# A two-layer attention and expert kernel: the last key unit, the query stretch, the routing input and the last two attention tiles in another order

## What was changed

The last key unit is projected before the outputs of the last expert group, and multiplied and combined there. The rotary products get four pairs of buffers in place of two. The second residual add and norm are done in halves; the second half is scaled on ScalarE. The query units and value tiles stand in another order. The router takes the raw rows of a tile: the mean is folded into its weights (`wr`), and the row's inverse deviation multiplies the logits afterwards; `row_norm` is gone. The tokens are ranked in four rounds (3, 3, 1 and 1 tiles) where there were three (4, 3, 1). For tiles 6 and 7 half of the diagonal copy, and for tile 7 half of the attended copy, moves to VectorE, and the output projections are cut into two halves of four chunks. The core of the diff:

```diff
+        turning = ((r3, 6144), (r3, 4096), (r2, 8192), (r2, 10240))
+        rc = [w[:, n:n + 1024].rearrange("p (o n) -> p o n", o=2) for w, n in turning]
+        rs = [w[:, n + 1024:n + 2048].rearrange("p (o n) -> p o n", o=2) for w, n in turning]
...
-            return (6, 4, 2, 0, 6, 4, 6, 4)[unit - 2 * HG]
+            return (6, 4, 2, 0, 6, 4, 4, 6)[unit - 2 * HG]
+
+        def turning_of(unit):
+
+            return unit % 4 if unit >= 2 * HG else 0
...
+            return 3 if t in (5, 6) else 6
...
+            rotate(2 * HG - 1, to_keys)
             inverse_root(2)
-            rotate(2 * HG - 1, to_keys)
...
             shift(0)
+            rotate(3 * HG + 1, to_queries)
+            shift(1)
             rotate(3 * HG + 2, to_queries)
-            shift(1)
             rotate(3 * HG + 3, to_queries)
...
-            scatter(0, 0, 4)
+            scatter(0, 0, 3)
+            scatter(1, 3, 2)
             row_inverse_root(NT - 1)
-            scatter(1, 4, 3)
-            scatter(2, 7, 1)
+            scatter(1, 5, 1)
+            scatter(2, 6, 1)
+            scatter(3, 7, 1)
...
-            copy_norm(1)
+            act.wait_ge(xnT_made, 3)
+            nc.scalar.copy(xnT[:, 0:512], ps[:, 4]).then_inc(xnT_ready, 1)
+            act.wait_ge(shiftn_ready, 3)
+            scale_and_shift(1).then_inc(xn_ready, 1)
+            act.wait_ge(xnT_made, 4)
+            nc.scalar.copy(xnT[:, 512:1024], ps[:, 5]).then_inc(xnT_ready, 1)
...
+            def copy_attended(t, halves):
+                act.wait_ge(o1T_made, t + 1)
+                if t == 6:
+                    act.wait_ge(rot_done, 4 * HG)
+                for u in range(halves):
...
-            for t in range(NT):
-                if t + 1 < NT:
-                    exponents(t + 1)
-                diagonal(t)
+            for t in range(NT - 2):
+                exponents(t + 1)
+                diagonal(t, 2)
                 if t >= 1:
                     copy_residual(t - 1)
                 if t >= 2:
-                    copy_row_norm(t - 2)
-                act.wait_ge(o1T_made, t + 1)
-                for u in range(2):
-                    nc.scalar.copy(o1T[:, :, 64 * u:64 * u + 64], ps[:, 6 + u].rearrange("p (c m) -> p c m", m=64)).then_inc(o1T_ready, 1)
-                if t == NT - 1:
-                    copy_row_norm(NT - 2)
-                    copy_residual(NT - 1)
-                    copy_row_norm(NT - 1)
+                    copy_turned_rows(t - 2)
+                if t == NT - 3:
+                    exponents(NT - 1)
+                copy_attended(t, 2)
+            diagonal(6, 1)
+            copy_attended(6, 2)
+            diagonal(7, 1)
+            copy_residual(5)
+            copy_turned_rows(4)
+            copy_attended(7, 1)
+            copy_turned_rows(5)
+            copy_residual(6)
+            copy_turned_rows(6)
+            copy_residual(7)
+            copy_turned_rows(7)
...
+                if unit >= 2 * HG + 3:
+                    dve.wait_ge(rot_done, unit - 3)
+                elif unit >= 2 * HG:
+                    dve.wait_ge(rot_done, 2 * HG)
...
+                if h == 1:
+                    rotary(2 * HG - 1)
...
-            link(nc.vector.tensor_tensor(x[:].rearrange("p (a j d) -> p j a d", a=2, j=4),
-                                         x[:].rearrange("p (a j d) -> p j a d", a=2, j=4),
-                                         ps[:, 4:8, 0:256].rearrange("p j (a d) -> p j a d", a=2), ALU.add))
-
-
-            moments(0)
+            for h in range(2):
+                new = x[:, 512 * h:512 * h + 512].rearrange("p (j d) -> p j d", j=4)
+                link(nc.vector.tensor_tensor(new, new, ps[:, 4:8, D * h:D * h + D], ALU.add))
+                if h == 0:
+                    moments(0)
+            nc.vector.scalar_tensor_tensor(wr, ps[:, 4, 2 * D:2 * D + E1], -CD / D, cols[:, COL_WR:COL_WR + E1], ALU.mult, ALU.add).then_inc(wr_ready, 1)
+            apply_norm(0).then_inc(xn_ready, 1)
             moments(1)
-            apply_norm(0).then_inc(xn_ready, 1)
-            apply_norm(1).then_inc(xn_ready, 1)
-            dve.wait_ge(sort_in, 16)
-            nc.vector.tensor_copy(tri[:], rows[:, SORT_TRI:SORT_TRI + P]).then_inc(tri_ready, 1)
-            nc.vector.memset(ones[:], 1.0).then_inc(tri_ready, 1)
-            nc.vector.tensor_copy(base[:], rows[:, SORT_BASE:SORTS]).then_inc(tri_ready, 1)
+            fold_mean(1)
...
+            def rest_of_diagonal(t):
+                dve.wait_ge(pT_made, t + 1)
+                dve.wait_ge(o1T_made, t)
+                for u in range(2):
+                    nc.vector.tensor_copy(pT[64 * u:64 * u + 64].rearrange("p (i h) m -> p i h m", h=2)[:, :, 1],
+                                          ps[64:128, 4:6].rearrange("p a (i m) -> p (a i) m", m=P)[:, :, 64 * u:64 * u + 64]).then_inc(pT_rest, 1)
...
-            def row_norm(t):
-                dve.wait_ge(xr_rstd, t + 1)
-                if t >= 2:
-                    dve.wait_ge(xrT_made, t - 1)
-                nc.vector.tensor_scalar(xr[:, t % 2], xp[t][:, 0:D], xp[t][:, MEAN:MEAN + 1], xp[t][:, RSTD:RSTD + 1], ALU.subtract, ALU.mult).then_inc(xr_ready, 1)
-
             def route(n, t, tiles=1):
 
+                dve.wait_ge(xr_rstd, t + tiles)
                 dve.wait_ge(route_ready, n + 1)
                 bank, c = logits_at(t)
-                nc.vector.tensor_tensor(rl[:, t:t + tiles], ps[:, bank, c:c + tiles * E1].rearrange("p (t e) -> p t e", e=E1),
-                                        over(rows[:, ROW_BR:ROW_BR + E1], tiles), ALU.add).then_inc(route_read, 1)
-                dve.wait_ge(route_read, n + 1)
+                if tiles == 1:
+                    link(nc.vector.scalar_tensor_tensor(rl[:, t], ps[:, bank, c:c + E1], xp[t][:, RSTD:RSTD + 1], rows[:, ROW_BR:ROW_BR + E1], ALU.mult, ALU.add))
+                else:
+                    link(nc.vector.tensor_tensor(rl[:, t:t + tiles], ps[:, bank, c:c + tiles * E1].rearrange("p (t e) -> p t e", e=E1),
+                                                 each(xp_rstd[:, t:t + tiles], E1), ALU.mult))
+                    link(nc.vector.tensor_tensor(rl[:, t:t + tiles], rl[:, t:t + tiles], over(rows[:, ROW_BR:ROW_BR + E1], tiles), ALU.add))
...
-            for unit in range(2 * HG - 1, 3 * HG + 2):
+            for unit in range(2 * HG, 3 * HG + 2):
                 rotary(unit)
             dve.wait_ge(mask_in, 16)
             mask_and_max(0)
             rotary(3 * HG + 2)
             mask_and_max(1)
+            normalise(0)
             rotary(3 * HG + 3)
-            normalise(0)
-            for t in range(NT):
-                if t + 2 < NT:
-                    mask_and_max(t + 2)
-                if t >= 2:
-                    row_norm(t - 2)
-                if t + 1 < NT:
-                    normalise(t + 1)
+            for t in range(NT - 2):
+                mask_and_max(t + 2)
+                normalise(t + 1)
                 if t >= 1:
                     row_moments(t - 1)
-                if t == NT - 1:
-                    find_slots(0, 0, 4)
-                if t == NT - 2:
-                    route(0, 0, 4)
-                    pick(0, 4)
-
-            row_norm(NT - 2)
-            route(1, 4, 3)
-            pick(4, 3)
-            row_moments(NT - 1)
-            find_slots(1, 4, 3)
-            row_norm(NT - 1)
-            route(2, NT - 1)
-            pick(NT - 1, 1)
-            find_slots(2, NT - 1, 1)
-
-            bank, c = rank_at(2)
+            sum_rows(7)
+            rest_of_diagonal(6)
+            scale_rows(7)
+            route(0, 0, 3)
+            pick(0, 3)
+            rest_of_diagonal(7)
+            find_slots(0, 0, 3)
+            row_moments(5)
+            dve.wait_ge(o1T_made, NT)
+            nc.vector.tensor_copy(o1T[0][:, :, 64:128], ps[:, 7].rearrange("p (c m) -> p c m", m=64)).then_inc(o1T_rest, 1)
+            route(1, 3, 3)
+            pick(3, 3)
+            row_moments(6)
+            find_slots(1, 3, 3)
+            route(2, 6)
+            pick(6, 1)
+            row_moments(7)
+            find_slots(2, 6, 1)
+            route(3, 7)
+            pick(7, 1)
+            find_slots(3, 7, 1)
...
+            keys(2 * HG - 1)
...
+            for u in range(2):
+                ins = mm(ps[64 * u:64 * u + 64, 4, 2 * D:2 * D + E1], share[:], cols[:, COL_WR:COL_WR + E1], start=True, stop=True)
             ins.then_inc(ffn0_ready, 1)
-            keys(2 * HG - 1)
...
-                tr(xrT_at(t), xr[:, t % 2], ident).then_inc(xrT_made, 1)
+                elif t == 5:
+                    pe.wait_ge(pT_ready, 28)
+                    pe.wait_ge(pT_rest, 4)
+                elif t >= 6:
+                    pe.wait_ge(xrT_ready, t - 1)
+                tr(xrT_at(t), xp[t][:, 0:D], ident).then_inc(xrT_made, 1)
...
-                return mm(ps[:, bank, c:c + E1], xrT[:, t], cols[:, COL_WR:COL_WR + E1], start=True, stop=True)
```

(189 more changed lines are left out.)

35 lines of the change are left out of this document (18 added, 17 removed).

## The program it belongs to

```python
x = x + channel_attention(layernorm(x), ctx)           # layer 0, 4 heads
x = x + top_k_experts(layernorm(x), gate_w, w1, w2)    # layer 0, 32 experts
x = x + L1_xattn(layernorm(x), ctx, wq, wk, wv, wo)
x = x + L1_ffn(layernorm(x), Wr, br, W1, b1, W2, b2)   # x: (16, 64, 128) f32

def L1_xattn(q, k, v, wq, wk, wv, wo):                 # 16 heads of 64
    qh, kh = rope(heads(q @ wq.T)), rope(heads(k @ wk.T))
    scores = where(window_mask, qh @ kh^T * 64 ** -0.5, -1e30)
    return heads_out(softmax(scores) @ heads(v @ wv.T)) @ wo.T

def L1_ffn(x, Wr, br, W1, b1, W2, b2):                 # 8 experts
    expert = argmax(x @ Wr.T + br)
    return (relu(x @ W1[expert].T + b1[expert]) @ W2[expert].T + b2[expert])
```

## The kernel as it stood

| | before |
|---|---|
| time, median of 3 runs (lowest to highest) | 233.68 us (232.09 to 234.9) |
| profiled execution: time / span | 230.22 / 228.4 us |
| mean granted TensorE clock of that execution | 0.909 |
| busy: TensorE matmul | 172.7 us (76%) |
| busy: VectorE | 155.9 us (68%) |
| busy: ScalarE | 94.0 us (41%) |
| busy: GpSimd | 91.3 us (40%) |

### Its profile

How to read it: one execution, slowest core, us unless ns; L and a number is a source line. 1 busy time by engine, 2 the same in 40 slices (tenths; PEclk the granted TensorE clock), 3 DMA queues, 4 the chain that set the end, 5 groups by cost and what they waited for, 6 DMA issues and landing times. The chain is left out here.

```text
span 228.4 us, 7641 instructions
## 1 busy us (share of the span) xinstructions
PE 172.7 (76%) x3175; PEld 124.1 (54%) x3175; DVE 155.9 (68%) x345; ACT 94.0 (41%) x170; POOL 91.3 (40%) x88
## 2 busy tenths in 40 slices
PE   0088498589999688998736988977988206999990
PEld 0064444224545543444435887967877105899990
DVE  1879697816646459897899989788544354577860
ACT  2572013326243313105113665777772021677740
POOL 2500434042234412999783332343006820054554
PEclk9999859979999979999955999999999755799999
DMA  6808189999999980000000000008900112230000
GB/s 234 349 6 304 70 334 425 425 416 429 397 336 273 182 121 3 3 0 0 4 4 3 6 3 6 3 3 290 427 29 26 48 32 63 57 78 25 23 18 7
DMA packets 12289, 31.19 MB, mean 137 GB/s; under 512 B 1360, under 2 KB 8530, under 8 KB 9952
## 3 DMA queue, kind: packets, MB, share of 16 engines
q1 hardware_dynamic: 11376, 29.54, 37.8%
q0 software_dynamic: 736, 1.07, 1.5%
q10 hardware_dynamic: 144, 0.11, 0.2%
HBM read 27.17 MB, written 4.00 MB: 136 GB/s over the span
## 5 line engine op out<-in xcount | busy, mean ns | idle before, releaser
L338 POOL TENSOR_TENSOR r<-r 128x512 f32<-128x512 f32 x16 | 20.3, 1271 | 47.6 <-DVE r L584 47.4
L583 DVE TENSOR_TENSOR r<-ps,con 128x1024 f32<-128x1024 f32 x16 | 19.5, 1220 | 8.7 <-PE ps L839 5.5
L397 POOL DMA_INDIRECT out<-r,token x15 | 14.7, 979 | 26.8 <-DVE token L805 25.3
L428 ACT COPY r<-ps 128x1024 f32<-128x1024 f32 x8 | 8.1, 1013 | 35.0 <-PE ps L832 35.0
L363 POOL TENSOR_TENSOR r<-r,small 128x1024 f32<-128x1024 f32 x8 | 15.4, 1919 | 17.5 <-DVE small L690 17.5
L490 ACT COPY r<-ps 64x512 f32<-64x512 f32 x32 | 18.5, 578 | 5.5 <-PE ps L1026 5.0
L339 POOL TENSOR_TENSOR r<-r 128x512 f32<-128x512 f32 x16 | 20.3, 1271 | 0.0
L1016 PE MATMUL ps<-r 32*64 32x64 f32 x1024 | 14.7, 246 | 6.5 <-issue 3.9
L1148 PE MATMUL ps<-r 128*128 128x128 f32 x120 | 18.5, 304 | 1.3 <-ACT r L522 1.3
L584 DVE TENSOR_TENSOR r<-ps,con 128x1024 f32<-128x1024 f32 x16 | 19.4, 1215 | 0.0
L1016 PEld LDWEIGHTS ps<-r 32*64 32x64 f32 x1024 | 13.0, 142 | 9.7 <-issue 7.6
(11 more groups left out here) (168 smaller groups left out, 336.6 us busy)
## 6 DMA issues: line engine op xcount, KB each, us to landing
r<-in_w SPq DMA_DIRECT2D x16, 1024.0 KB, 8.3
r<-in_fw SPq DMA_DIRECT2D x2, 2048.0 KB, 10.5
sorted_x<-rows SPq DMA_DIRECT2D x1, 2423.5 KB, 22.8
r<-sorted_x SPq DMA_DIRECT2D x15, 65.5 KB, 1.8
x<-in_x SPq DMA_DIRECT2D x1, 512.0 KB, 3.9
cx<-in_ctx SPq DMA_DIRECT2D x1, 512.0 KB, 5.5
cxT<-in_ctxT SPq DMA_DIRECT2D x1, 512.0 KB, 6.3
wk<-in_wk SPq DMA_DIRECT2D x1, 512.0 KB, 6.8
```

Of the source, the lines that this page charges most:

```text
L338: nc.gpsimd.tensor_tensor(dst(n, 2 * c), rc[r][:, 0], rs[r][:, 1], ALU.subtract)
L583: nc.vector.tensor_tensor(rc[r].rearrange("p o (b s) -> p (o b) s", s=S), src, over(cos, 16), ALU.mult)
```

## Timing with the edit

Run time went up by 6.4%.

| | before | after |
|---|---|---|
| time, median of 10 runs (lowest to highest) | 233.68 us (231.35 to 234.9) | 248.72 us (246.81 to 251.39) |
| ratio of after to before, 95% interval | | 1.0641 (1.0587 to 1.0695) |
| profiled execution: time / span | 230.22 / 228.4 us | 250.56 / 248.7 us |
| mean granted TensorE clock of that execution | 0.909 | 0.871 |

The changed kernel is 15.0 us slower. Some executions of each of these kernels show a lower granted clock and take longer; the ratios leave them out, so a ratio can differ from the quotient of the medians.

A forecast was written before the change was run, and what follows sets the result against it. It took the kernel to be bound by chains between VectorE, GpSimd, ScalarE and TensorE, no engine full. Gains of 3 + 2 + 1.85 + 1, about 8 us, less 1 for routing, gave 233.7 - 7 = 226.7 us, between 222.5 and 231.

The forecast's parts named there:

- the other terms of the sum: First probabilities 3 us, last two tiles 2, tail 1.85 and 1; less 1 us for added routing steps and fourth round.
- The key unit inside the expert layer: End of expert layer: matmuls delay expert outputs about 1.9 us, products free; first query products within 0.5 us of before.
- Tile 0's scores come 1 us sooner: First tiles: one value tile less ahead of the scores; probabilities some 4 us earlier, 3 us reaching the steady tiles.
- The steady tiles do not change: Steady tiles: the loop between ScalarE and TensorE sets the pace and is not changed.
- The last two tiles save about 2 us: Tiles 6 and 7: copies shared with VectorE and exponents 7 ahead of a copy save about 2 us.
- The tail saves 1.85 us of norm and 1 us at the root: Last tile's routing: raw rows remove 1.85 us; two scatters less before the root, up to 2 us, 1 counted.
- The rival: Tiles 6 and 7: VectorE's longer order holds TensorE, half clock two blocks more: 236 us; slower by over 1% given 0.05.

## Looking back

### Why the prediction was wrong

The main cause of the 15.0 us is a wait that the prediction did not name. The change also moved VectorE's wait for the sort table, with two casts and a fill, from behind the norm to a place ahead of the bias adds of the turned expert outputs. The table lands at 86.5 us; the first bias add, which began at 75.6 before the change, now began at 86.9. VectorE waited 10.1 us, TensorE 8.8 us for VectorE, and everything behind slipped by 11.3 us. With only those four instructions put back behind the norm the changed kernel took 239.3 us beside 231.3 (ratio 1.030 instead of 1.064); with only them moved early, the kernel before took 237.6 us beside 231.3 (ratio 1.028). So the wait is worth 6 to 8 us of the 15. Of the 11.3 us by which the add into x slipped, 9.1 go with it; the other 2.2 stay, with 1.98 us of the key unit's matmuls now standing ahead. Without the wait the kernel was still 3% slower than before, where the forecast was 3% faster, so the other terms of the sum failed too.

Point by point:

- **The key unit inside the expert layer costs 1.9 us of matmuls, its products are free in an idle stretch of VectorE, and with 2.4 us of products less behind the norm the first query products stay within 0.5 us of before.** This is the step that failed: they came 11.9 us later (102.97 us against 91.08). Only what the change meant to put there was priced, and the wait that came with it was put at nothing. The trace of before had the number: the sort table's DMA is issued at 79.95 us and takes 6.8 us to land, so it lands 11 us after the start of the first bias add. What was priced was sized well: with the casts back, the add into x comes 2.2 us later than before, and the products fit into the stretch ahead of the second bias add (2.70 us idle before the change; the 2.65 us that the prediction read stand ahead of the add into x). Putting the unit back behind the expert layer gave 240.7 us against 239.3, with overlapping intervals, so the two sides about cancel. Even so the first query products are not within 0.5 us: with the casts back they came 3.4 us late (94.48) in one execution and 1.4 us late (92.49) in another whose program is the same up to there. In the first the granted clock was 0.70 in the 10 us from the add on and TensorE stood idle for 2.65 us ahead of the transposes of the first norm half; in the second it was 0.83 and 1.30 us; before the change 0.89 and 0.53 us.
- **Tile 0's scores come 1 us sooner, its probabilities 4 us, and 3 us of it reaches the tiles.** Wrong in sign. From the first query products to the mask of tile 0 it is 16.5 us before the change and 17.5 after; from that mask to the first scaling 11.6 and 11.9 us, to the mask of tile 2 13.7 and 15.3 us. By the program the first transpose can use early probabilities, but the attention of tile 0 stands on TensorE behind the scores of tile 3, which need the mask of tile 2, which stands on VectorE behind the last query unit. That unit was moved behind two score stages and a value tile. Taking only the exponents of tile 0 ahead of value tile 7 moved the wait to the last query unit, and no gain was seen (241.5 us beside 232.9, where without that move it was 239.3 beside 231.3). The old order of the last query units and value tile 7, put back on top of the casts and earlier scatters, brought the ratio from 1.031 to 1.010 (by the medians from 1.030 to 1.019). How it does so is not shown: from the add into x the mask of tile 2 comes 42.9 us later with the old order and 42.4 with the new, against 39.1 before the change.
- **The steady tiles do not change.** From the mask of tile 2 to that of tile 7 it is 33.1 us before and 34.9 after. The loss is in the first two of these tiles, 11.7 us before and 14.1 after, with a mean granted clock of 0.83 and 0.64 there; the last three take 21.4 and 20.8 us. The sum had no term for it, and its cause was not tried.
- **The last two tiles save about 2 us.** Only 1.0 us is seen, between the mask and the scaling of tile 7. From that scaling to the last residual copy it is 11.2 us before and 11.6 us after.
- **The tail saves 1.85 us of norm and 1 us at the root, which has two scatters less ahead of it.** The norm is gone, and the tail is 3.8 us longer, from the last scaling to the first sorted block (27.8 us against 24.0). The root of tile 7 has one scatter more ahead of it, five and not four: its input was ready at 194.1 us and it started at 198.87; before the change these were 177.4 and 178.61. The scatters as a whole start late: GpSimd takes the root of tile 6 ahead of its first scatter, as before, but VectorE now does that tile's moments behind two routing rounds, so the first scatter begins 12.2 us behind the last scaling instead of 8.4. The eight scatters take 12 us from the first start to the last landing, and both the root of tile 7 and the start of the block stage hang on them. With the casts back and the root of tile 6 moved behind three scatters the first sorted block came 3.8 us sooner in the trace, but the time fell by only 1.0 us, which is not resolved.
- **The rival (VectorE's order holds TensorE back in tiles 6 and 7, lower clock behind it).** Its sign was right, its place was not: from the mask to the scaling of tile 7 it is 1.0 us less. The lower clock behind them was there, as a small part: the last stage, whose work did not change, is 1.24 us longer, with a mean granted clock of 0.84 against 0.89.

On order the Trainium skill, "PSUM — Partial Sum Buffer", section "Engine vs sequencer instructions", says that "ScalarE/VectorE/GpSimdE queues are strict FIFO". The trace agrees: two bias adds whose turned inputs were ready at 75.3 and 81.4 us started at 86.9 and 89.5 (the second behind the key unit's products too), after casts whose results the ranks first used at 184.9 us.

With the casts, the scatters and two places of ScalarE's order mended together, the kernel took 235.2 us beside 232.9 (ratio 1.016, 1.009 to 1.022). With the casts, the scatters and the old order of the last query units the profiled execution spans 234.8 us against 228.4. Of these 6.4 us, 2.0 lie ahead of the add into x, 4.1 between the add and the mask of tile 0 (29.5 against 25.4 us; the half norm and the query units stand there, and the granted clock in the 10 us from the add on is 0.71 against 0.89), and the later stages about cancel. What of this is the half norm, the order of the other query units, the split tiles or the four routing rounds was not tried apart and stays open.

### What to carry to other kernels

List every wait that a change moves, also the small ones with casts behind them, and look up in the trace of before when what it waits for lands: on an engine that works in order, an early wait holds back all that stands behind it, here by 8 to 9 us. Work that is made ready sooner gains only if the next engine's program can use it; follow it to the first instruction that needs something else, here the mask of tile 2. When results are consumed by a queue of equal slow steps (eight scatters, 1.26 us apart), look at the start of the first one and at what stands between them: here both moved, though what that cost is not resolved.

### What the runs showed of the hardware

Issuing a 128 KB DMA held SyncE's queue for 14.5 to 14.9 us in the kernels before and after the change, and for 13.1 to 14.2 us in the seven others, where the issue of the next table took 0.43 to 0.67 us. It stood behind a store of 2,423.5 KB in small packets (5,111 of the 5,623 packets between 60 and 95 us are under 2 KB); a run without that store was not made, so that the store is the reason is not shown. The next table was issued only after it and landed 6.6 us later.

After 8.8 us in which TensorE did nothing the granted clock was 0.50, its lower level, from the next matmuls on: four of 128x512 took 3.17 us, where four such took 1.88 us at full clock. An idle stretch of that length is not needed for it: before the change, with gaps of only 0.6 to 0.7 us since 75 us, four such took 3.13 us at the same place, and with the casts back 1.98 us in one execution and 3.33 us in another.
